# Pairwise products with one 26x26 product per batch in four 32-column parts, TensorE in a loop

### What is the reference?

```
interactions = jnp.einsum('bfd,bgd->bfg', embeddings, embeddings)
flat_interactions = interactions[:, _TRIU_I, _TRIU_J]   # triu_indices(27, k=1)
flat_embeddings = embeddings.reshape(B, -1)
return jnp.concatenate([flat_embeddings, flat_interactions], axis=1)
```

### What does the change do?

Each batch gets a product of its own, 26 x 26, written to one of four 32-partition parts of PSUM; the wanted block lies at one place, so one copy takes it to gram instead of three. gram_ps has four slots of one bank instead of two of two banks, and pairs has one buffer instead of two. TensorE runs an inner loop over two tiles inside a loop over the four supers, and VectorE and ScalarE run a loop over supers. TensorE reads its tiles from two fixed stage buffers, which GpSimd fills by copying from eight (before: eleven) buffers of x. Loads and stores go in groups of four tiles. The diff, cut to its core:

```diff
 P = 128
 GROUP = 4
-HALF = 2
-HALF_ROW = 64
+ROW = 32
 SUPER = 4
+X_SLOTS = 8
 BANK = 512
-X_SLOTS = 11
...
+    gram_slots = 2 * gram_units
...
-        tile_x = [sb(f"tile_x{s}", [P, feats, dim]) for s in range(slots)]
+        tile_x = [sb(f"tile_x{s}", [P, feats, dim]) for s in range(X_SLOTS)]
+        stage = [sb(f"stage{s}", [P, feats, dim]) for s in range(2)]
         xT = [sb(f"xT{s}", [P, P, feats]) for s in range(2)]
         gram = sb("gram", [used, SUPER * groups, firsts])
-        pairs = [sb(f"pairs{s}", [P, GROUP, n_pairs]) for s in range(2)]
+        pairs = sb("pairs", [P, GROUP, n_pairs])
...
-        gram_ps = [ctx.enter_context(nc.psum_tensor(f"gram_ps{s}", [P, gram_unit, HALF_ROW], F32)) for s in range(2)]
+        gram_ps = [ctx.enter_context(nc.psum_tensor(f"gram_ps{s}", [P, gram_unit, ROW], F32))
+                   for s in range(gram_slots)]
...
         @block.sync
         def _(sp):
             def load(t):
-                sp.dma_start(tile_x[t % slots][:], rows(x, t)).then_inc(x_loaded[t % slots], 16)
+                sp.dma_start(tile_x[t % X_SLOTS][:], rows(x, t)).then_inc(x_loaded[t % X_SLOTS], 16)
+
+            def load_again(t):
+                sp.wait_ge(staged, 2 * (t - X_SLOTS + 1))
+                sp.wait_ge(x_stored[t % X_SLOTS], 16 * (t // X_SLOTS))
+                load(t)

             def store(t):
                 if t == 0:
-                    for h in range(2):
-                        sp.wait_ge(first_half[h], 16)
-                else:
-                    sp.wait_ge(x_loaded[t % slots], 16 * (t // slots) + (0 if t % slots == 0 else 16))
+                    sp.wait_ge(first_half, 16)
+                sp.wait_ge(x_loaded[t % X_SLOTS], 16 * (t // X_SLOTS + 1))
                 dst = rows(out, t)[:, 0:flat].rearrange("p (f d) -> p f d", f=feats)
-                sp.dma_start(dst, tile_x[t % slots][:]).then_inc(x_stored[t % slots], 16)
-
-            for h in range(2):
+                sp.dma_start(dst, tile_x[t % X_SLOTS][:]).then_inc(x_stored[t % X_SLOTS], 16)
+
+            for h, landed in enumerate((first_half, x_loaded[0])):
                 f0, f1 = half_cut[h], half_cut[h + 1]
-                sp.dma_start(tile_x[0][:, f0:f1, :], x[0:P, f0:f1, :]).then_inc(first_half[h], 16)
-            for t in range(1, slots):
+                sp.dma_start(tile_x[0][:, f0:f1, :], x[0:P, f0:f1, :]).then_inc(landed, 16)
+            for t in range(1, X_SLOTS):
                 load(t)
-            for t in range(late):
+            for t0 in range(0, tiles - X_SLOTS, SUPER):
+                for t in range(t0, t0 + SUPER):
+                    store(t)
+                for t in range(t0, t0 + SUPER):
+                    load_again(t + X_SLOTS)
+            for t in range(tiles - X_SLOTS, tiles):
                 store(t)
-            for t in range(slots, tiles):
-                before = t - slots
-                sp.wait_ge(tr_filled, tr_fill(before, units - 1) + 1)
-                sp.wait_ge(x_stored[before], 16)
-                load(t)
-            for t in range(late, tiles):
-                store(t)
-            for s in range(min(2, supers)):
-                sp.wait_ge(pairs_stored[s], 16 * ((supers - s + 1) // 2))
-            for s in range(slots):
-                sp.wait_ge(x_stored[s], 16 * ((tiles - s + slots - 1) // slots))
+            sp.wait_ge(pairs_stored, 16 * supers)
...
         @block.gpsimd
         def _(pool):
+            for s in range(2):
+                pool.sem_inc(tr_copied[s], 2)
+            pool.sem_inc(gram_filled, 2 * gram_units)
+            pool.sem_inc(pairs_free, 1)
             nc.gpsimd.memset(ident[:], 0.0).then_inc(ident_zero, 1)
             pool.wait_ge(ident_zero, 1)
             nc.gpsimd.affine_select(out=ident[:], in_=ident[:], compare_op=ALU.not_equal, fill=1.0, base=0,
                                     pattern=[[-1, P]], channel_multiplier=1).then_inc(consts_ready, 1)
-            for s in range(supers):
+
+            def copy_to_stage(t):
+                if t >= 2:
+                    before = t - 2
+                    pool.wait_ge(tr_filled, fills * (before // SUPER) + fill_at(before % SUPER, units - 1) + 1)
+                for h in range(2):
+                    if t == 0 and h == 0:
+                        pool.wait_ge(first_half, 16)
+                    elif t == 0 or h == 0:
+                        pool.wait_ge(x_loaded[t % X_SLOTS], 16 * (t // X_SLOTS + 1))
+                    f0, f1 = half_cut[h], half_cut[h + 1]
+                    nc.gpsimd.tensor_copy(stage[t % 2][:, f0:f1, :],
+                                          tile_x[t % X_SLOTS][:, f0:f1, :]).then_inc(staged, 1)
+
+            def store_pairs(s):
                 for u in (units - 2, units - 1):
-                    wait_fill_copied(pool, turn_fill(s, u))
+                    wait_fill_copied(pool, s, fill_at(SUPER, u))
                 dst = out[bass.ds(s * P * SUPER, P * SUPER)].rearrange("(t b) n -> t b n", b=GROUP)
-                pool.dma_start(dst[:, :, flat:flat + n_pairs], pairs[s % 2][:]).then_inc(pairs_stored[s % 2], 16)
+                pool.dma_start(dst[:, :, flat:flat + n_pairs], pairs[:]).then_inc(pairs_stored, 16)
+
+            for t in range(tiles):
+                if t % SUPER == 2 and t > SUPER:
+                    store_pairs(t // SUPER - 1)
+                copy_to_stage(t)
+                if t % SUPER == SUPER - 1 and t > SUPER:
+                    pool.wait_ge(pairs_stored, 16 * (t // SUPER))
+                    pool.sem_inc(pairs_free, 1)
+            store_pairs(supers - 1)
...
+            def wait_slot_free(i, h, fill):
+
+                pe.wait_ge(tr_copied[fill % 2], fills * i + 2 * units * h + 2 * (fill // 2 + 1))
+
+            def transpose_unit(i, h, m, u):
+                fill = fill_at(m, u)
+                if u % 2 == 0:
+                    pe.wait_ge(staged, 2 * SUPER * i + 4 * h + 2 * m + u // 2 + 1)
+                wait_slot_free(i, h, fill)
                 for half, (f0, f1) in enumerate(halves(u)):
                     for f in range(f0, f1):
-                        last = nc.tensor.transpose(tr_ps[fill % 2][:, half, f - f0, :], tile_x[t % slots][:, f, :],
-                                                   ident[:])
+                        last = nc.tensor.transpose(tr_ps[fill % 2][:, half, f - f0, :], stage[m][:, f, :], ident[:])
                 last.then_inc(tr_filled, 1)

-            def gram_products(t, u):
+            def gram_products(i, h, m, u):
                 if u == 0:
                     for v in (units - 2, units - 1):
-                        wait_fill_copied(pe, tr_fill(t, v))
-                if t > 0:
-                    pe.wait_ge(gram_copied[u], t)
+                        fill = fill_at(m, v)
+                        pe.wait_ge(tr_copied[fill % 2], fills * i + 2 * units * h + 2 * (fill // 2 + 2))
+                slot = gram_units * m + u
+                pe.wait_ge(gram_copied[slot], SUPER // 2 * i + h + 1)
                 for q in range(gram_unit):
-                    b0 = (u * gram_unit + q) * GROUP
-                    for h in range(GROUP // HALF):
-                        two = xT[t % 2][:, b0 + HALF * h:b0 + HALF * (h + 1), :]
-                        last = nc.tensor.matmul(gram_ps[u][HALF_ROW * h:HALF_ROW * h + half_rows, q, 0:half_cols],
-                                                two.rearrange("p b f -> p (b f)")[:, 1:HALF * feats],
-                                                two[:, :, 0:firsts], start=True, stop=True)
+                    for n in range(GROUP):
+                        one = xT[m][:, (u * gram_unit + q) * GROUP + n, :]
+                        last = nc.tensor.matmul(gram_ps[slot][ROW * n:ROW * n + firsts, q, 0:firsts],
+                                                one[:, 1:feats], one[:, 0:firsts], start=True, stop=True)
                 last.then_inc(gram_filled, 1)

-            def turn(s):
-                for u in range(gram_units):
-                    pe.wait_ge(gram_copied[u], SUPER * (s + 1))
+            def turn(i):
+                for slot in range(gram_slots):
+                    pe.wait_ge(gram_copied[slot], SUPER // 2 * (i + 1) + 1)
                 for u in range(units):
-                    fill = turn_fill(s, u)
-                    wait_slot_free(fill)
+                    fill = fill_at(SUPER, u)
+                    wait_slot_free(i, 0, fill)
                     for f in range(turn_cut[u], turn_cut[u + 1]):
                         n = f - turn_cut[u]
                         last = nc.tensor.transpose(tr_ps[fill % 2][:, n // 4, n % 4, 0:used], gram[0:used, :, f],
@@ -185,76 +204,66 @@
                     last.then_inc(tr_filled, 1)

             pe.wait_ge(consts_ready, 1)
-            pe.wait_ge(gap_zeroed, 2)
-            for u in range(units):
-                transpose_unit(0, u)
-            for t in range(tiles):
-                for u in range(gram_units):
```

(131 more changed lines are left out.)

4 lines of the change are left out of this document (1 added, 3 removed).

### What did one profiled run look like?

The page is one execution under the profiler, slowest core; times in us unless marked ns, Lnnn a source line. Parts: engine busy times, 40 slices in busy tenths (PEclk is TensorE's granted clock), DMA queues, the critical chain, the costliest instruction groups (busy, mean ns, idle before and its releaser), DMA issues.

```text
span 154.2 us, 5655 instructions
## 1 busy us (share of the span) xinstructions
PE 127.6 (83%) x2584; PEld 117.5 (76%) x2584; DVE 73.6 (48%) x178; ACT 70.1 (45%) x153; POOL 3.7 (2%) x10
## 2 busy tenths in 40 slices
PE   0399999869979995989979998999899989853850
PEld 0398999859869985979869897988789979753840
DVE  4044746444654663455455563646356373740320
ACT  3045366427471565345562654554633737332310
POOL 1000000000002000000001000000001000000010
PEclk9999999999999999999999999999999999998576
DMA  5999999999999999999999999999999999998305
GB/s 151 445 416 445 417 438 410 441 410 431 420 420 373 401 430 394 421 416 424 423 427 423 419 416 429 420 423 420 413 420 424 409 394 417 427 410 355 146 25 187
DMA packets 5543, 59.85 MB, mean 388 GB/s; under 512 B 592, under 2 KB 592, under 8 KB 1552
## 3 DMA queue, kind: packets, MB, share of 16 engines
q1 hardware_dynamic: 4752, 56.63, 88.3%
q0 software_dynamic: 768, 2.88, 4.8%
HBM read 28.31 MB, written 31.19 MB: 386 GB/s over the span
## 4 chain that ended last, share of the span: by engine, by line
PE 73%; issue 9%; DMA 7%; ACT 5%; DVE 2%; SPq 1%; POOLq 0%; DVEq 0%
PE gram_ps L170 36%; PE tr_ps L156 29%; PE tr_ps L183 9%; DMA tile_x<-in_x_dram 7%; ACT gram L222 2%; DVE pairs L239 2%; ACT gram L217 1%; ACT xT L208 1%; SPq L109 1%; POOLq L42 0%; DVEq L42 0%; DVEq L232 0%; POOLq L81 0%
## 5 line engine op out<-in xcount | busy, mean ns | idle before, releaser
L170 PE MATMUL gram_ps<-xT 128*53 128x52 f32 x2048 | 59.0, 214 | 7.6 <-issue 7.5
L170 PEld LDWEIGHTS gram_ps<-xT 128*53 128x53 f32 x2048 | 54.0, 129 | 13.6 <-issue 11.3
L156 PE MATMUL tr_ps<-ident,tile_x 128*128 128x128 f32 x432 | 56.9, 285 | 8.8 <-DMA tile_x<-in_x_dram 6.5
L156 PEld LDWEIGHTS tr_ps<-ident,tile_x 128*128 128x128 f32 x432 | 49.2, 146 | 11.1 <-issue 9.0
L208 ACT COPY xT<-tr_ps 128x512 f32<-128x512 f32 x64 | 39.2, 638 | 37.5 <-PE tr_ps L156 37.0
L208 DVE COPY xT<-tr_ps 128x384 f32<-128x384 f32 x64 | 34.4, 557 | 38.7 <-PE tr_ps L156 36.5
L217 ACT COPY gram<-gram_ps 117x416 f32<-117x416 f32 x16 | 8.1, 506 | 29.0 <-PE gram_ps L170 29.0
L183 PE MATMUL tr_ps<-ident,gram 117*128 117x117 f32 x104 | 15.7, 314 | 4.4 <-ACT xT L208 2.2
L217 DVE COPY gram<-gram_ps 117x416 f32<-117x416 f32 x16 | 9.5, 592 | 20.6 <-PE gram_ps L170 20.6
L222 DVE COPY gram<-gram_ps 26x416 f32<-26x416 f32 x32 | 18.7, 584 | 0.8
L183 PEld LDWEIGHTS tr_ps<-ident,gram 117*128 117x128 f32 x104 | 14.3, 212 | 5.8 <-issue 4.6
(11 more groups left out here) (1 smaller groups left out, 0.1 us busy)
## 6 DMA issues: line engine op xcount, KB each, us to landing
out_dram<-tile_x SPq DMA_DIRECT2D x16, 1728.0 KB, 47.8
tile_x<-in_x_dram SPq DMA_DIRECT2D x15, 1728.0 KB, 23.6
out_dram<-pairs POOLq DMA_DIRECT2D x4, 702.0 KB, 13.5
tile_x<-in_x_dram SPq DMA_DIRECT2D x1, 896.0 KB, 5.4
tile_x<-in_x_dram SPq DMA_DIRECT2D x1, 832.0 KB, 6.9
```

The costliest lines, as they stand in the source:

```text
L156: last = nc.tensor.transpose(tr_ps[fill % 2][:, half, f - f0, :], tile_x[t % slots][:, f, :], ident[:])
L170: last = nc.tensor.matmul(gram_ps[u][HALF_ROW * h:HALF_ROW * h + half_rows, q, 0:half_cols], two.rearrange("p b f -> p (b f)")[:, 1:HALF * ...
```

### What were the times without the change?

| what | value |
|---|---|
| time, median of 3 (lowest, highest) | 155.64 us (154.71 to 156.78) |
| time of the profiled execution | 156.05 us |
| span in its profile | 154.2 us |
| PE busy | 127.6 us (83%), 2584 instructions |
| PEld busy | 117.5 us (76%), 2584 instructions |
| DVE, ACT, POOL busy | 73.6, 70.1, 3.7 us |
| instructions, all engines | 5655 |
| granted TensorE clock, mean | 0.97 |
| DMA busy by slice of 3.86 us, in tenths | 5999999999999999999999999999999999998305 |
| bytes moved | 59.85 MB, mean 388 GB/s |
| chain of waits | PE 73%, issue 9%, DMA 7%, ACT 5%, DVE 2% |
| products, L170 | PE 59.0 us busy, 2048 instructions |
| transposes, L156 | PE 56.9 us busy, 432 instructions |
| turn, L183 | PE 15.7 us busy, 104 instructions |
| small copies of gram, L222 | DVE 18.7 us in 32, ACT 15.9 us in 32 |

### Faster or slower?

The kernel now needs 3.5% more time.

The changed kernel takes 161.05 us (median of 4, 160.71 to 161.33), the kernel before 155.39 us beside it: 1.0352 times as long, 95% interval 1.0276 to 1.0427. It is slower, but by about a tenth of what was forecast.

The account below looks back on a forecast made before the run. DMA engines and TensorE bound the kernel before almost equally; fetching TensorE's program would then set the pace. 9 us start, 22 blocks at 6.5 us, 15 to 23 more at 2.5 to 3 us: about 205 us, range 165 to 245.

Parts of the forecast that it names:

- The inner loop's body ... would be fetched anew in every turn if it isn't kept: TensorE's inner loop: its 566 pairs, or 4.5 blocks of program, are fetched again each turn unless kept.
- the sum: Whole kernel: 9 us start, 22 blocks at 6.5 us, the other 15 to 23 at 2.5 to 3 us: about 205 us.
- 37 to 45 blocks of program: TensorE's program: 4632 pairs make 37 blocks instead of 20; with broken blocks at the jumps, about 45.
- the 2.5 to 3 us of the sum: Estimated time per block for the 15 to 23 blocks after the DMA engines stop being full at 143 us.
- The pace with full DMA engines: TensorE's program fetch: one block takes about 6.5 us while the DMA engines are full, however fast TensorE is.
- The strongest other outcome: Rival: loop body stays in reach, issue pauses (9% of chain) vanish, products shorten, DMA sets about 148 us; faster given 0.13.
- Its last term: End of the strongest other outcome: DMA alone sets the kernel's time, about 148 us.
- GpSimd's staging: GpSimd's copies into stage buffers: 3 to 6 us a tile, under the 9.7 us available; first half adds about 2 us.
- The small copies that the change saves: The two 26-row copies that the change removes: claimed to be off the path before.

### Why was the prediction wrong?

The forecast was 205 us (165 to 245), and 161.05 us was measured. The change is slower, as was forecast, but that is luck: the reason was another.

The step that failed: "The inner loop's body ... would be fetched anew in every turn if it isn't kept", and the sum then counted 37 to 45 blocks of program. The body is kept. The instruction queue recorded 4 packets of 16 KB in the changed kernel and 20 before, and after the first turn the pauses between blocks are gone: the products waited 12.9 us for blocks in the whole kernel. The rest of that reasoning holds where there is no loop: with the loops written out straight, the changed kernel fetched 36 blocks, 6 to 7 us apart while the DMA engines were full, waited 79.2 us for them in its products and took 234.5 us. (Blocks that came with the DMA engines nearly idle took 3.3 to 3.7 us in dense products, not the 2.5 to 3 us of the sum.) The pace with full DMA engines had been read rightly from the pauses of the kernel before; whether a loop stays in reach can't be read from a trace of straight code, and there it was guessed. "Runtime: NRT & Kernel Launch" of the Trainium skill, section "Instruction fetch mechanics", gives TensorE room for 128 KiB or 2048 instructions, filled in blocks of 16 KiB; by that figure, as an estimate, the body's 1132 instructions fit. The trace agrees: packets of 16,384 bytes, and no more of them after the one at 38.7 us, early in the second turn. The same section also says that only two blocks are held and that a jump out of them forces a fetch; this trace contradicts that, with no recorded fetch in the last six of the eight turns of a body of 4.5 blocks.

The strongest other outcome that was named had this mechanism: the body stays, the pauses vanish, the four parts shorten the products, and DMA alone sets about 148 us. The first three came true, the pauses from the second turn on. The product instructions took 9.9 instead of 28.8 ns each, and TensorE ended at 140.9 instead of 148.4 us, although the first turn lost 13 us to block fetches and then ran in part at the lower clock. Its last term was wrong: fifteen of the sixteen DMA engines ended at about 146 us, but one ended at 158.6 us.

The main cause of the slowdown is that one engine, and it is late because the changed kernel executes 10067 instructions instead of 5655. Instructions of TensorE and of GpSimd, the two engines tried, lengthen the work of this one DMA engine. With 3840 trivial GpSimd instructions added to the kernel before, and nothing of TensorE or of the transfers of x touched, its last packet of x moved from 149.3 to 154.35 us. With 4096 product instructions taken out of the changed kernel it moved from 158.6 to 151.8 us, and the kernel took 154.61 us instead of 161.05 us. Thinner GpSimd copies left it at 157.8 us, and the changed kernel's order of loads and stores, put into the kernel before, left it at 148.8 us. The lateness so comes to 1.3 to 1.7 ns an instruction: (154.35 - 149.3) / 3755 with the added ones; (158.6 - 151.8) / 4096 with those taken out; (158.6 - 2 - 149.3) / 4412 for the change, without 2 us in which the late engine also stored its share of the last pairs. Single packets of that engine, when it works alone, show more, 2.3 to 2.5 ns an instruction; why the sum comes to less isn't shown.

GpSimd's staging was sized rightly: 51.3 us in 16 tiles is 3.2 us a tile, against 3 to 6 us. The small copies that the change saves were said to be off the path; the chain of waits before has ScalarE's on it for 3.7 us (2.4%). Against an error of 44 us this counts for little.

What stays open is what an instruction asks of that DMA engine. Nothing of it stands in a queue of the profile; it shows only as longer packets of that engine. Every run here was taken with the profiler's records on. That it is the writing of those records, and nothing that an execution without them would pay, can't be ruled out.

### What carries over to other kernels?

Where the DMA engines are full from start to end, look for the one that ends last, not at their mean: a share of 0.06 and 27 GB/s in the last stretches is one engine of sixteen. Smaller products in more parts can finish TensorE sooner (9.9 instead of 28.8 ns an instruction) and still lose if they double the instructions. A loop on TensorE pays when straight code waits for its blocks: here it was 161 us against 234.5 us.

### What did the runs show of the hardware?

- One block of program, 16 KB or about 126 load-and-multiply pairs, came every 6 to 7 us while the DMA engines were full, and every 3.3 to 3.7 us in dense products when they were nearly idle. Straight code that uses a block faster than that stands still: 79.2 us in all here.
- A loop body of 566 pairs ran the last six of its eight turns without a recorded fetch (4 packets in all, against 36 for the same work written out).
- With fifteen DMA engines idle, a 13,824-byte packet of the last one took 523 ns with no engine computing, 554 ns at 22 instructions a us and 697 ns at 103 a us, mostly TensorE's, and 557 ns at 26 GpSimd instructions a us: 2.3 to 2.5 ns an instruction. If that time were spent on transfers at the packet's own 26.8 GB/s (13,824 bytes in 516 ns), it would be, as an estimate, some 65 bytes an instruction.
